# Conditional MoE layer: the front end cut into eight groups of 512 tokens, all ahead of the first tile step, and the gates moved to the final sum

**Trace summary.** The page is one execution under the profiler, slowest core; times in us unless marked ns, Lnnn a source line. Parts: engine busy times, 40 slices in busy tenths (PEclk is TensorE's granted clock), DMA queues, the critical chain, the costliest instruction groups (busy, mean ns, idle before and its releaser), DMA issues.

```text
span 268.6 us, 6497 instructions
## 1 busy us (share of the span) xinstructions
PE 184.0 (69%) x1351; PEld 168.4 (63%) x1352; DVE 144.8 (54%) x457; ACT 135.7 (51%) x409; POOL 151.4 (56%) x186
## 2 busy tenths in 40 slices
PE   0195631969410995899995987887999999993000
PEld 0031211869410895899995977777999999993000
DVE  2698999983495353244542533333545545540293
ACT  1069820322100384478883764656787888783000
POOL 3300008506777777787777777777777765455000
PEclk9999595555555699799999999999999999999555
DMA  6599400001112443432223322322333321110798
GB/s 222 154 327 312 127 0 1 0 2 40 51 45 66 109 103 104 112 95 73 73 62 89 86 74 67 73 78 83 106 100 100 97 73 38 42 35 9 243 379 315
DMA packets 24362, 27.95 MB, mean 104 GB/s; under 512 B 4948, under 2 KB 16503, under 8 KB 24338
## 3 DMA queue, kind: packets, MB, share of 16 engines
q1 hardware_dynamic: 19394, 18.99, 25.0%
q0 software_dynamic: 4352, 8.50, 9.5%
q10 hardware_dynamic: 592, 0.20, 0.3%
HBM read 16.12 MB, written 12.01 MB: 105 GB/s over the span
## 4 chain that ended last, share of the span: by engine, by line
PE 37%; DVE 22%; POOL 13%; DMA 10%; issue 8%; SPq 7%; ACT 2%; ACTq 0%; POOLq 0%; DVEq 0%
PE ps L874 15%; PE ps L884 15%; POOL results L383 6%; POOL rows L351 6%; PE ps L818 3%; DMA se<-in_L_cond_subj_emb_dram,idx 2%; DVE H L609 2%; DVE H L608 2%; PE ps L866 2%; DMA Q<-results 2%; SPq L254 2%; DVE Q L578 2%; DVE Z L763 2%; DMA idx<-in_itok_B_dram 2%; DMA results<-y,tile_in 2%
## 5 line engine op out<-in xcount | busy, mean ns | idle before, releaser
L500 ACT ACTIVATE hid<-ps,B 128x128 f32<-128x128 f32 x284 | 81.5, 368 | 56.1 <-PE ps L874 54.4
L383 POOL DMA_INDIRECT results<-y,tile_in x71 | 71.3, 1004 | 29.5 <-issue 17.8
L351 POOL DMA_INDIRECT rows<-H,place x64 | 63.2, 987 | 29.3 <-issue 16.5
L874 PE MATMUL ps<-hT,w_tile 128*128 128x128 f32 x568 | 78.0, 282 | 0.0
L884 PE MATMUL ps<-W,hid 128*128 x568 | 75.9, 277 | 0.1
L874 PEld LDWEIGHTS ps<-hT,w_tile 128*128 128x128 f32 x568 | 71.2, 197 | 0.8
L884 PEld LDWEIGHTS ps<-W,hid 128*128 128x128 f32 x568 | 69.9, 194 | 0.3 <-issue 0.3
L729 DVE COPY w_tile<-W 128x512 f32 x71 | 33.0, 465 | 36.3 <-issue 36.3
L753 DVE TENSOR_TENSOR y<-ps,B 128x128 f32<-128x128 f32 x71 | 20.7, 291 | 38.3 <-PE ps L884 35.2
L866 PE MATMUL ps<-ident,tile_in 128*128 128x128 f32 x71 | 20.4, 287 | 16.9 <-DMA tile_in<-rows 16.9
L507 ACT ACTIVATE y<-y,tile_in 128x128 f32<-128x128 f32 x71 | 28.6, 403 | 6.2 <-issue 1.9
(11 more groups left out here) (161 smaller groups left out, 130.9 us busy)
## 6 DMA issues: line engine op xcount, KB each, us to landing
tile_in<-rows SPq DMA_DIRECT2D x71, 65.0 KB, 1.9
X<-in_x_dram SPq DMA_DIRECT2D x4, 512.0 KB, 5.8
W<-in_L_cond_exp_w_dram SPq DMA_DIRECT2D x1, 2048.0 KB, 9.8
Z<-results SPq DMA_DIRECT2D x8, 256.0 KB, 5.9
Q<-results SPq DMA_DIRECT2D x8, 256.0 KB, 6.0
out_dram<-X SPq DMA_DIRECT2D x8, 256.0 KB, 5.8
results<-y,tile_in POOLq DMA_INDIRECT x71, 2.3
rows<-H,place POOLq DMA_INDIRECT x64, 2.4
```

The source lines that it names most:

```text
L351: pool.indirect_dma_start(out=rows[:, :], out_offset=bass.IndirectOffsetOnAxis(ap=place[:, k, t:t + 1], axis=0), in_=H[:, t, :], in_offset ...
L383: pool.indirect_dma_start(out=results[:, :], out_offset=bass.IndirectOffsetOnAxis(ap=tile_in[:, k, D + 1:D + 2].bitcast(i32), axis=0), in_ ...
L500: last = act.activation(hid[:, (k - 1) % 2, c, :], pHid[(k - 1) % 2][:, c // 2, c % 2, :], ACT.Relu, bias=B1[:, bass.ds(b + c, 1)])
L874: last = mm(pHid[k % 2][:, c // 2, c % 2, :], w1_tile[:, k % 4, c * P:(c + 1) * P], hT[:, k % 2, :], start=True, stop=True)
```

**Old kernel.**

- median time: 269.92 us
- the profiled execution: 270.36 us, span 268.6 us
- PE busy: 184.0 us (69%)
- DVE busy: 144.8 us (54%)
- ACT busy: 135.7 us (51%)
- POOL busy: 151.4 us (56%)
- first send on POOL (L351): in the stretch 60 to 64 us
- POOL, sends and returns: 64 of mean 987 ns, 71 of mean 1004 ns
- granted TensorE clock: 1.00 until 20 us, 0.5 from 40 to 88 us, 1.00 in most of the tile steps
- from 80 to 120 us: PE 28.4 us busy, ACT 19.2, DVE 17.3, POOL 30.6
- from 200 to 245 us: PE 44.2 us busy, ACT 35.9, DVE 21.7, POOL 28.4
- from 245 to 268 us: DVE 10.6 us busy, DMA engines 77% busy

**Task.**

```python
h = (x - mu) * rsqrt(var + 1e-5) * ln_g + ln_b            # over the 128 channels
h_norm = (h - h.mean(1)) * rsqrt(h.var(1) + 1e-8)         # over the 32 tokens of a sample
se = subj_emb[subject_ids]
hyp = relu(se @ hyp_w1 + hyp_b1) @ hyp_w2 + hyp_b2
sty = relu(hyp @ sty_w1 + sty_b1) @ sty_w2 + sty_b2
gamma, beta = split(sty, 2); gamma = softplus(gamma) + 1e-8
h = h_norm * gamma[:, None, :] + beta[:, None, :]
gates, idx = top_k(softmax(h @ router_w), 2); gates /= gates.sum(-1)
out = x + sum over the two of gates_k * (relu(h @ w1[e_k] + b1[e_k]) @ w2[e_k] + b2[e_k])
```

**Modification.** A group is now 16 samples (512 tokens), with 8 sample segments of 4 tokens on consecutive partitions. Each group goes through seven steps of its own, and every second group through an eighth, which lists the tiles that are known by then (four phases in place of the two groups). The order of these steps is one list for all engines, with two to three groups under way at a time; the whole list stands ahead of tile step 0. The mean over a sample's tokens is a matmul with `sample`, the centred values are transposed, the scale and shift are made on the transposed values, and a second transpose makes the rows. The choice uses `max` and `max_index`. The positions come from matmuls of the choices with `lower` and `ones`. The gates are no longer sent with the rows; they are made after the last group, and multiply the two results at the final sum. In a tile step the copy of the transposed tile moves from VectorE to ScalarE, and ScalarE no longer scales `y`. The embedding is picked by a matmul with a one-hot matrix. All tiles have a buffer of their own in `tile_in`; `y` has 24; 32 sends are ahead of the first return, and two follow each return until all are sent.

```diff
-PHASE_T = 8
-FIRST_PHASE = (0, 1, PHASES)
-AHEAD = 36
-SPREAD = 25
-RING = 16
+GROUPS, GT = 8, 4
+GN = GT * P
+LISTED = (1, 3, 5, 7)
+TILES_BY = [TOPK * GN * (g + 1) // P - (E - 1) for g in LISTED]
+STATS, NORM, CENTRE, SPREAD, MIX, CHOOSE, PLACE, LIST = range(8)
+GATE_A, GATE_B = 8, 9
+BEGINS = (0, 3, 6, 9, 13, 17, 21, 25)
+ORDER = sorted((BEGINS[g] + s, g, s) for g in range(GROUPS) for s in range(LIST + 1 if g in LISTED else LIST))
+ORDER = [(g, s) for _, g, s in ORDER] + [(0, GATE_A), (0, GATE_B)]
+ALONE = len(ORDER)
+SHARED = len(ORDER) - ALONE
+Y_RING, IN_RING = 24, 16
+SENDS_AHEAD, SENDS_A_RETURN = 32, 2
...
         # vector
+            def front(g, s):
+                if s == STATS:
+                    dve.wait_ge(x_in[g], 16)
+                    for i in range(GT):
+                        last = V.bn_stats(stats[:, n, i, :], X[:, g, i, :])
+                    settle(last)
+                    for i in range(GT):
+                        last = V.bn_aggr(mv[:, g, i, :], stats[:, n, i, :])
+                    last.then_inc(var_ready, 1)
+                elif s == NORM:
...
+                    dve.wait_ge(sd_ready, g + 1)
+                    settle(V.reciprocal(rstd[:, g, :], sd[:, g, :]))
+                    V.scalar_tensor_tensor(mrstd[:, g, :], mv[:, g, :, 0], -1.0, rstd[:, g, :], ALU.mult, ALU.mult).then_inc(rstd_ready, 1)
+                    for i in range(GT // 2):
+                        last = V.tensor_scalar(z[:, n, i, :], X[:, g, i, :], mv[:, g, i, 0:1], rstd[:, g, i:i + 1], ALU.subtract, ALU.mult)
...
+                elif s == CENTRE:
+                    dve.wait_ge(mean_ps, g + 1)
+                    V.tensor_tensor(z[:, n, :, :], z[:, n, :, :], over(pM, GT), ALU.subtract).then_inc(zc_ready, 1)
+                elif s == SPREAD:
+                    dve.wait_ge(sq_ready, g + 1)
+                    settle(V.tensor_reduce(vz[:, n, :], sq[:, n, :].rearrange("d (i b h) -> d b i h", i=GT, h=GH), AX.XY, ALU.add))
+                    V.tensor_scalar(vt[:, n, :], vz[:, n, :], g2[:, 0:1], EPS_IN, ALU.mult, ALU.add).then_inc(vt_ready, 1)
+                elif s == MIX:
...
+                    dve.wait_ge(sdt_ready, g + 1)
+                    settle(V.reciprocal(A[:, n, 0, :], sdt[:, n, :]))
+                    settle(V.tensor_tensor(A[:, n, 1, :], A[:, n, 0, :], GG[:, samples], ALU.mult))
...
+                    settle(V.tensor_tensor(by_sample(hT[:, n, :]), by_sample(pZ), spread(A[:, n, 1, :]), ALU.mult))
+                    V.tensor_tensor(by_sample(hT[:, n, :]), by_sample(hT[:, n, :]), spread(betaT[:, samples]), ALU.add).then_inc(h_ready, 1)
+                elif s == CHOOSE:
+                    dve.wait_ge(logit_ps, g + 1)
...
+                    settle(V.tensor_copy(L[:, ts, :], pL.rearrange("p (i e) -> p i e", e=E)))
+                    for i in range(GT):
+                        last = V.max(m8[:, GT * g + i, :], L[:, GT * g + i, :])
+                    settle(last)
+                    for i in range(GT):
+                        last = V.max_index(ix[:, n, i, :], m8[:, GT * g + i, :], L[:, GT * g + i, :])
...
+                    V.tensor_tensor(M[:, n, :, :], mk[:, n, 0, :, :], mk[:, n, 1, :, :], ALU.add).then_inc(m_ready, 1)
+                elif s == PLACE:
+                    dve.wait_ge(pos_ps, g + 1)
+                    V.tensor_copy(base[:, g + 1, :], pP[:, GT * E:]).then_inc(base_ready, 1)
...
+                        V.tensor_reduce(place[:, g, :, :], prod[:, :, :, :], AX.X, ALU.add).then_inc(place_ready, 1)
+                elif s == LIST:
+                    list_tiles(LISTED.index(g))
...
+            for g in range(GROUPS):
+                dve.wait_ge(back_in[g], 16 * TOPK)
+                for i in range(GT):
+                    last = V.scalar_tensor_tensor(X[:, g, i, :], back[1][:, g, i, :], gate[:, 1, GT * g + i:GT * g + i + 1], X[:, g, i, :], ALU.mult, ALU.add)
+                settle(last)
+                dve.wait_ge(scaled, g + 1)
+                V.tensor_tensor(X[:, g, :, :], X[:, g, :, :], back[0][:, g, :, :], ALU.add).then_inc(out_ready, 1)
...
         # scalar
+                elif s == CENTRE:
+                    act.wait_ge(zT_ps, g + 1)
+                    act.activation(sq[:, n, :], pZ, ACT.Square).then_inc(sq_ready, 1)
+                elif s == SPREAD:
+                    act.wait_ge(vt_ready, g + 1)
+                    act.activation(sdt[:, n, :], vt[:, n, :], ACT.Sqrt).then_inc(sdt_ready, 1)
...
+                elif s == MIX:
+                    act.wait_ge(back_ps, g + 1)
...
+                    for k in range(TOPK):
+                        act.activation(H[:, k, g, :, 0:D], pH.rearrange("p (i d) -> p i d", d=D), ACT.Copy).then_inc(rows_ready, 1)
...
         # tensor
+                if s == NORM:
...
+                    for i in range(GT):
+                        last = mm(pM, sample[:, :], z[:, n, i, :], start=(i == 0), stop=(i == GT - 1))
+                    last.then_inc(mean_ps, 1)
+                elif s == CENTRE:
...
+                    for i in range(GT):
+                        last = nc.tensor.transpose(pZ[:, P * i:P * (i + 1)], z[:, n, i, :], ident[:, :])
+                    last.then_inc(zT_ps, 1)
+                elif s == MIX:
...
+                    for i in range(GT):
+                        last = mm(pL[:, E * i:E * (i + 1)], hT[:, n, P * i:P * (i + 1)], w_router[:, :], start=True, stop=True)
+                    last.then_inc(logit_ps, 1)
...
+                    for i in range(GT):
+                        last = nc.tensor.transpose(pH[:, P * i:P * (i + 1)], hT[:, n, P * i:P * (i + 1)], ident[:, :])
+                    last.then_inc(back_ps, 1)
+                elif s == CHOOSE:
...
+                    mm(pP, ones[0:1, :], many(base[0:1, g, :], GT + 1), start=True, stop=False)
+                    mm(pP[:, 0:GT * E], lower[:, :], M[:, n, :, :], start=False, stop=False)
+                    for i in range(GT):
+                        last = mm(pP[:, E * (i + 1):], ones[:, :], many(M[:, n, i, :], GT - i), start=False, stop=(i == GT - 1))
+                    last.then_inc(pos_ps, 1)
...
+            for g, s in ORDER[:ALONE]:
+                front(g, s)
...
+            for i in range(len(ORDER) - ALONE, NT + 2):
+                tile_step(i)
...
         # gpsimd
+            for s in range(SENDS_AHEAD):
+                send(s)
+            for i in range(NT):
+                give_back(i)
+                at_send = SENDS_AHEAD + SENDS_A_RETURN * i
+                for s in range(min(at_send, todo), min(at_send + SENDS_A_RETURN, todo)):
+                    send(s)
```

More of the change, by code:

```diff
@@ L159, in conditional_moe_kernel @@
+        row_of, bias_of, expert_of = (tile_of[:, :, n] for n in range(3))
+        ga = sb("ga", [P, 2, GROUPS * GT, E])
+        gs = sb("gs", [P, 6, GROUPS * GT])
+        gate = sb("gate", [P, TOPK, GROUPS * GT])
+        tile_in = sb("tile_in", [P, NT, ROW])
         w1_tile = sb("w1_tile", [P, 4, FF])
+        xT = sb("xT", [P, 2, P])
         hid = sb("hid", [P, 2, FC, P])
-        y = sb("y", [P, RING, D])
+        y = sb("y", [P, Y_RING, D])
+        back = [w[:, :].rearrange("p (g i d) -> p g i d", i=GT, d=D) for w in (W1, W2)]
@@ L174, in conditional_moe_kernel @@
[L174 to L179, removed]
+        pZ, pH = ps[:, 0, :], ps[:, 1, :]
+        pM = ps[:, 2, 0:D]
+        pL, pP = ps[:, 3, 0:GT * E], ps[:, 3, 32:32 + (GT + 1) * E]
+        pSeT, pHyp1, pHyp2, pSty1 = ps[0:SE, 4, 0:B], ps[0:SH, 5, 0:B], ps[0:SH, 6, 0:B], ps[0:S2, 7, 0:B]
@@ new lines, in conditional_moe_kernel, with second_half, pX, pY @@
+        pGam, pBet = ps[:, 4, B:2 * B], ps[:, 5, B:2 * B]
+        pB1 = ps[:, 7, 0:E * FC]
+        def second_half(i):
+            return i >= SHARED and (i - SHARED) % 2 == 0
+        def pX(i):
+            return ps[:, 2 if second_half(i) else 6, 0:P]
+        def pY(i):
+            return ps[:, 3 if second_half(i) else 7, 0:D]
+        def pHid(i, c):
+            return ps[:, (0 if second_half(i) else 4) + c // 2, c % 2 * P:(c % 2 + 1) * P]
+        def used_before(i):
+            return i - 1 if i < SHARED else i - 2
@@ L203, in conditional_moe_kernel @@
[L203 to L207, removed]
-        block = ctx.enter_context(nc.Block())
[L212 to L217, removed]
+        loaded = [sem(f"loaded{n}") for n in range(IN_RING)]
@@ new lines, in conditional_moe_kernel, with tokens @@
+        returned = [sem(f"returned{n}") for n in range(Y_RING)]
+        x_ps, x_sb, w1_sb, hid_ps, hid_sb, y_ps, y_sb = (
+            sem(n) for n in ("x_ps", "x_sb", "w1_sb", "hid_ps", "hid_sb", "y_ps", "y_sb"))
+        back_in = [sem(f"back{g}") for g in range(GROUPS)]
+        scaled, out_ready, out_done = sem("scaled"), sem("out_ready"), sem("out_done")
+        block = ctx.enter_context(nc.Block())
+        def tokens(ap, g):
+            return ap[GB * g:GB * (g + 1)].rearrange("b (h i) d -> (b h) i d", i=GT)
@@ L219, in _, with column @@
+        def column(v):
```

(192 more changed lines are left out.)

776 lines of the change are left out of this document (282 added, 494 removed).

**Outcome.** The edit cost 18.2% of the run time.

| | before | after |
|---|---|---|
| median time | 269.92 us | 319.36 us (2 runs, 319.32 to 319.40) |
| ratio | | 1.182 (1.174 to 1.190) |
| span of the profiled execution | 268.6 us | 317.7 us |
| first first-product matmul | 88.7 us | 148.9 us |
| from there to the last tile's transpose | 150.5 us | 139.9 us |

A forecast was written before the change was run, and what follows sets the result against it. It took the wait for all eight groups as the cost and TensorE's pace as the tile steps' bound: 114 + 134 + 32.4 = 280 us of span, 282 us of time, rounded to 280 us, range 263 to 296.

The forecast's parts named there:

- The direction: Whole kernel: slower by over 2% was given 0.67, within 2% 0.17, faster by over 2% 0.16.
- The waits within a group: Front end, each group: 4 us of waiting not covered by the neighbour, beside 7.5 us of VectorE work.
- The front end's whole length: Start to first tile: 114 us, 27 us later than before.
- the style network: Start of the front end, before the groups: 12 us.
- the last group's chain: Front end, the last group going through its chain of steps: 17 us.
- the last list and the gates: End of the front end, the last group's list and the gates: 5 us.
- the first tile having to wait for all eight groups: Front end: what the change costs, making the time to the first tile 27 us longer.
- The tile steps: First tile to last transpose: TensorE sets 1.89 us a tile, near 134 us, 18 us less than before.
- GpSimd would keep up: Tile steps: GpSimd's 32 remaining sends and 71 returns, 1.30 us each, take 134 us beside the tiles.
- The final sum: End of the kernel: four gated adds and one wide add a group on VectorE make it 3 us longer.
- the 1.8 us between span and time: Whole kernel: added to the 280 us span it gives 282 us, rounded to 280 for partial cover.

**Why the prediction was wrong.**

The direction was forecast, the size was not: 280 us with a range up to 296, against 319.36 us.

- **The waits within a group.** The prediction took 7.5 us of VectorE work and 4 us of waiting that the neighbour does not cover, 11.5 us a group. Measured were 16.0 us a group (the centring of the first group at 15.9 us, of the last at 128.2). This is the step that failed, and it is the main cause of the outcome. VectorE was busy for 70.2 us in the first 140 us, at most 8.8 us a group, so at least 7.2 us of the 16.0 are waiting: the work was 1.3 us too small at most, the waiting at least 3.2 us. The waits were taken as largely covered because two groups are under way. They are hardly covered: in the one list that all engines follow, nearly the whole chain of a group stands ahead of the next group's mean matmul. From the mean of group 6 to the end of its positions everything is one chain over three engines, 15.2 us, and group 7's mean starts behind it. What shows it: with the steps merely reordered so that a group begins every 2 steps, and not one instruction more or less, the kernel took 280.4 us, 39 us less, with 10.0 us a group and the first product at 111.2 us instead of 148.9. There the next group's mean and centring stand ahead of the logits. With the statistics of every group made twice, 6.3 us more work for VectorE, the first product came only 1.6 us later: VectorE as a whole was not full.
- **The front end's whole length.** 114 us to the first tile were forecast, 27 us later than before. The first product came at 148.9 us. Of the 35 us difference, 7 x 4.5 = 31.5 are the time a group. The other terms were near: 12 us for the style network, and the first group's mean started at 13.8; 17 for the last group's chain, which took 15.2 from its mean to its positions; 5 for the last list and the gates, where 7.6 passed until the first product.
- **Would overlapping tiles and front end have helped?** The prediction put the cost on the first tile having to wait for all eight groups. Whether letting it start sooner helps stays open. When the tile steps were let in after 26 of the 62 front steps, the time was 361.6 us: the first tile was transposed at 71 us, and the last group's positions came at 238.5 us instead of 141.1. That trial also had fewer buffers for the tiles and one send a return in place of two.
- **The tile steps.** 134 us at 1.89 us a tile were forecast; measured were 139.9 us. The pace was right (20.00 of 20 us of TensorE busy from 160 to 220 us). What was missed is a single wait of 6.2 us for eight writes of filling in front of the last phase's loads, together with 1.7 us of slower matmuls right behind it: with those writes moved ahead of the wait for the sends the kernel took 311.6 us, 7.8 less. That GpSimd would keep up was right.
- **The final sum.** 3 us more were forecast; the part from the last transpose to the end was 28.9 us against 29.4. The gated adds take VectorE 1.13 us and the wide add 0.69 us a group, and they go on while ScalarE scales and the stores run.
- **What the new front end costs at best.** With a group every 2 steps and the filling written early the kernel took 275.4 us, still 1.021 times before (1.017 to 1.026). With the order alone changed TensorE is busy for 72.4 us in the 103 us ahead of the first tile, against 41.4 us in the 87 us of the kernel before: the position matmuls alone are 25.1 us in its records (lines 704, 705, 707), where the kernel before had 2.4 us (lines 828, 829), and the means with `sample` and the second transposes are 16.4 and 8.8 us. The prediction counted these matmuls only as waits. What holds a group at 10 us there is not shown. Neither engine was full: from 30 to 90 us TensorE was busy for 50.9 us and VectorE for 48.7.

In sum: 34.9 us too few before the first product, 5.9 too few in the tile steps, 3.5 too many at the end, 37 us of span in all. The forecast of 280 us also left out the 1.8 us between span and time, which the prediction names and then rounds away; that is the rest of the 39 us, within half a us.

**What to carry to other kernels.**

A software pipeline over groups is as deep as the lists of the engines allow, not as deep as the number of groups under way: take the longest chain of one group, and look how much of it stands ahead of the next group's first matmul. To pass the last matmuls alone gained nothing here (15.4 us between the means with the next mean ahead of the position matmuls, 15.2 with it behind); to pass the logits too brought a group to 10.0 us. When every engine follows one common list, the distance between the groups is one number that is worth a trial before anything else; here it was worth 39 us without touching any work (only the distances of 2 and of 3 to 4 steps were run). An added wait for several small DMAs in series (eight writes, 8 us) in front of a load belongs as early as its inputs are known.

**What the runs showed of the hardware.**

The granted clock of the records did not follow the speed of the matmuls in the front end. Before, four transposes of 128 x 128 took 1.09 us at a granted clock near 0.5 (line 812, at 43.6 us); after, four took 1.09 us at a granted clock of 1.00 (line 694 or 679). In after, the eight records of a first product took 2.05 us at 148.9 us and 1.06 us at 212.9 us, both in windows with a granted clock of 1.00. And the eight records of a group's mean, 2.04 to 2.06 us in the front end of after (line 670), took 1.13 us when they ran between tile steps. The rows, two of after and the last of the kernel with the tile steps beside the front end:

```profile
148.91 2.05 PE L727 MATMUL ps<-xT,w_tile 128*128 128x128 f32 x8 [7.34 <-DVE w_tile L609]
...
212.86 1.06 PE L727 MATMUL ps<-xT,w_tile 128*128 128x128 f32 x8
```

```profile
163.00 1.13 PE L670 MATMUL ps<-z,sample 128*128 128x128 f32 x8 [1.84 <-ACT z L383]
```

The two speeds differ by nearly 2, as the levels 1.2 and 2.4 GHz do, and the slower one came in the front end, where TensorE was busy for 2.4 to 8.2 us of each 10 us; with a group every 2 steps it was busy for 9.0 of the 10 us from 80 us on, and the mean at 83.5 us still took 2.05 us. So the front end of after most likely ran at the lower level whatever the record says. The Trainium skill (TensorE: Matmul & The Clock Gate, "Seeing it yourself") warns that the trace's clock events have been seen to be unreliable on trn2; these rows agree. It is no part of the forecast's miss: the transposes and logits from which the prediction took its prices, in the front end before, ran at the slower speed too. But it is part of what the new front end costs: about 8.1 us of group 6's 15.2 are matmuls that others wait for, and by the ratio of 1.13 to 2.05 they would be some 3.6 us shorter at the faster speed. That is an estimate from these rows, and no run tried it.

The other surprise is how little an early start of the tiles is worth beside a front end of short dependent steps: with the two mixed, TensorE was busy for 12 to 16 us in each 20 us from 160 to 260 us, and yet made 62 to 123 matmuls in them, where alone it makes 182; the granted clock in these windows was 0.66 to 0.91.
